# Edge rows of a graph layer: transfers of three chunks behind count steps in place of transfers of nine

## The chip, the core and the metric

The kernel runs on one core of a Trainium2 chip. The core has five engines with queues of their own: TensorE (PE, with its weight loads shown as PEld), VectorE (DVE), ScalarE (ACT), GpSimd (POOL) and SyncE (SP). Here SP computes nothing; it waits on semaphores and issues transfers. The core's 16 DMA engines carry the transfers of all queues. The metric is the device time of the kernel in microseconds (us).

## What is computed

6250 nodes carry 64 features; 206250 edges, sorted by destination, carry 64 features each. Every node is normalized and clipped at zero, every edge adds its source node's row to its own row, the sums go to the destination nodes, and a two-layer network follows.

```python
def _L0_gnn_ref(node_feat, edge_feat, src, dst, W1, b1, W2, b2):
    msg = node_feat[src] + edge_feat
    agg = jax.ops.segment_sum(msg, dst, num_segments=node_feat.shape[0])
    h = jax.nn.relu(agg @ W1 + b1)
    return h @ W2 + b2
h = jnp.maximum(_layernorm(x, axis=-1), 0.0)
x = x + _L0_gnn_ref(h, edge_attr_64, src, dst, L0_gnn_W1, L0_gnn_b1, L0_gnn_W2, L0_gnn_b2)
```

## The kernel before, in words

The nodes are cut into 49 tiles of 128, worked in 25 pairs (`DTS`; the last pair has one tile; `LAST` is 24). All of it is written out by hand: each engine has one program, in a fixed order, and waits on semaphores that the others raise.

The node part. For each pair GpSimd gathers rows of `dst` (L489) so that VectorE can find where a node's edges begin (`count_below`, L626), and then gathers each node's sources (`gather_slots`, L509). VectorE turns them into one-hot rows in batches (`hots`, L675), five batches a pair. TensorE multiplies these into counts, how often each source row belongs to each node (`count`, L831). A batch is cut into three count steps, so a full pair has 15 steps (`STEPS`), and `step_index(j, u)` numbers them through; the last matmul of a step raises the semaphore `counted`. ScalarE copies each step's counts out of PSUM (L407).

TensorE's program runs over j. In turn j it makes the counts of pair j in five rounds of three steps (steps 0 to 2, 3 to 5, and so on), and between them the sums of pair m = j - 1 from the counts made a turn earlier (`high_sums` L844, `low_sums` L852).

The edge part. The edges of a tile lie in one range of 18 chunks (`CK`) of 256 edges. SP loads the range into one of four buffers, `edges[t % 4]`, with 576 KB in each of two transfers (`load_edges`, L279). TensorE multiplies it with a one-hot table of destinations (`edge_sums`, L866, 72 matmuls a tile): in turn j round 1 does the first tile of pair j - 1 and round 3 the second one. Its first matmul waits for the buffer's semaphore `edges_in`, its last raises `edges_done`.

SP's order in turn j: it loads the numbers where the pair's ranges begin, then the pair's rows of `dst` (`load_dst_rows`, L284), for which GpSimd waits in `make_rel`; then the edges of both tiles; in turn 2 also a last column of `dst` and a store of the normalized rows (`h_rows`, L329), which are for a fallback path; and last the finished output rows of pair j - 2 (`store_rows`, L291), behind a wait for VectorE's `rows_added`. Ahead of the edges of tile t it waits until tile t - 4 is used up (`edges_done`, L277). Since each turn of SP ends with that store, SP runs with TensorE's turns, about one pair of edges ahead.

Of the kernel before, what the change touches and what calls it, by code (L numbers as in the profile page):

```python
# [6 lines left out]
def build_gnn_layer(nc, x, src, dst, edge, w1, b1, w2, b2, out):  # L7
# [26 lines left out]
    CK, KK, W = 18, 2, 24  # L34
    CHUNK = P * KK
    RANGE = CK * CHUNK
    SLOT_EDGES = 4
    TILES_E = CK * KK

    BATCH = 26  # L40
    ROUNDS, STEPS = 5, 15
# [21 lines left out]
    def step_index(j, u):  # L63
        return STEPS * j + u
# [10 lines left out]
    def tiles_in(j):  # L75
        return 2 if j < LAST else 1
# [11 lines left out]
    with ctx:  # L88
        def sb(name, shape, dt=f32):
            return ctx.enter_context(nc.sbuf_tensor(name, shape, dt))  # L90
# [4 lines left out]
        def sem(name):  # L95
            return ctx.enter_context(nc.semaphore(name))
# [5 lines left out]
        arena = [counts[b][:, :, :].rearrange("p s q -> p (s q)") for b in range(2)]  # L102
        edges = [sb(f"edges{b}", [P, CK, KK * F]) for b in range(SLOT_EDGES)]
        e_hot = [sb(f"e_hot{b}", [P, TILES_E, W]) for b in range(2)]
        lo_hot = [sb(f"lo_hot{b}", [P, BATCH, P], bf16) for b in range(2)]
# [128 lines left out]
        hots_made, counted, copied = sem("hots_made"), sem("counted"), sem("copied")  # L234
        dst_rows_in = [sem("dst_rows_in0"), sem("dst_rows_in1")]
        rel_made, rel_turned, rel_copied, e_hots = sem("rel_made"), sem("rel_turned"), sem("rel_copied"), sem("e_hots")
        edges_in = [sem(f"edges_in{b}") for b in range(SLOT_EDGES)]
        edges_done, sums_done = sem("edges_done"), sem("sums_done")
# [9 lines left out]
        with nc.Block() as block:  # L248
# [11 lines left out]
            def _(sp):  # L260
# [11 lines left out]
                        for rows in last_groups:  # L272
                            sp.dma_start(x_sb[rows, NT - 1, :], x[(NT - 1) * P:N, :][rows, :]).then_inc(x_in[s], 16)

                def load_edges(t, first):
                    if t >= SLOT_EDGES:
                        sp.wait_ge(edges_done, t - SLOT_EDGES + 1)  # L277
                    for c in range(0, CK, CK // 2):
                        sp.dma_start(edges[t % SLOT_EDGES][:, c:c + CK // 2, :],  # L279
                                     edge[bass.ds(first + c * CHUNK, RANGE // 2), :].rearrange(  # L280
                                         "(c p k) f -> p c (k f)", p=P, k=KK)).then_inc(edges_in[t % SLOT_EDGES], 16)

                def load_dst_rows(j, h, first):
                    sp.dma_start(dst_rows[j % 2][h * CK:(h + 1) * CK, :],  # L284
                                 dst[bass.ds(first, RANGE)].rearrange("(c e) -> c e", e=CHUNK)
                                 ).then_inc(dst_rows_in[j % 2], 16)
# [11 lines left out]
                def load_weights():  # L298
                    sp.dma_start(w1_sb[0:F, :], w1[:, :]).then_inc(w_in, 16)
                    sp.dma_start(w1_sb[F:2 * F, :], w1[:, :]).then_inc(w_in, 16)  # L300
                    sp.dma_start(w2_sb[:, :], w2[:, :]).then_inc(w_in, 16)
                    sp.dma_start(b1_col[:, :], b1[:].rearrange("(p o) -> p o", o=1)).then_inc(w_in, 16)
                    sp.dma_start(b2_all[:, :], b2[:].rearrange("(o f) -> o f", o=1).to_broadcast([P, F])).then_inc(w_in, 16)

                for j in range(DTS):
                    if j < LAST:
                        sp.wait_ge(r0_made, j + 1)
                        _, firsts = nc.values_load_multi_w_load_instructions(
                            r0_i[0:1, 2 * j:2 * j + 2], engines=[mybir.EngineType.SP], min_val=0, max_val=E - RANGE,
                            skip_runtime_bounds_check_because="held to the last range of edges")  # L310
                    else:
                        firsts = [E - RANGE]
                    if j >= 2:
                        sp.wait_ge(rel_made, j - 1)
                    for h in range(tiles_in(j)):
                        load_dst_rows(j, h, firsts[h])
                    if j == 0:
                        load_weights()
                        sp.wait_ge(matched, 1)
                    for h in range(tiles_in(j)):  # L320
                        load_edges(2 * j + h, firsts[h])
                    if j == 2:
                        with nc.allow_non_contiguous_dma(reason="the first dst of each following row"):
                            sp.dma_start(dst_sb[0:ROWP - 1, PER:PER + 1],
                                         dst[PER:E].rearrange("(p e) -> p e", e=PER)[:, 0:1]).then_inc(next_in, 16)
                        sp.dma_start(dst_sb[ROWP - 1:ROWP, PER:PER + 1],
                                     dst[E - 1:E].rearrange("(p e) -> p e", e=1)).then_inc(next_in, 16)
                        sp.wait_ge(h_made, SLICES)
                        sp.dma_start(h_dram.rearrange("(t p) f -> p t f", p=P), h_sb[:, :, :]).then_inc(h_out, 16)  # L329
                    if j >= 2:  # L330
                        store_rows(j - 2)
# [455 lines left out]
            def _(pe):  # L787
# [69 lines left out]
                def edge_sums(m, h, tiles):  # L857
                    t = 2 * m + h
                    for i in tiles:
                        c, k = i // KK, i % KK  # L860
                        if i == 0:
                            pe.wait_ge(edges_in[t % SLOT_EDGES], 32 * (t // SLOT_EDGES + 1))
                            pe.wait_ge(e_hots, t + 1)
                        low = h * P + lows[m // LAST][c]
                        half = slice(k * F, (k + 1) * F)
                        last = nc.tensor.matmul(sum_ps[m % 2][half, low:low + W],  # L866
                                                edges[t % SLOT_EDGES][:, c, k * F:(k + 1) * F], e_hot[h][:, i, :],
                                                start=False, stop=False, skip_group_check=True)
                        if i == TILES_E - 1:
                            last.then_inc(edges_done, 1)  # L870
# [26 lines left out]
                for j in range(DTS + 1):  # L897
                    m, f = j - 1, j - 2
                    for v in range(ROUNDS):
# [9 lines left out]
                        if m >= 0:  # L909
# [14 lines left out]
                            if v % 2 == 1 and v // 2 < tiles_in(m):  # L924
                                edge_sums(m, v // 2, range(TILES_E))
                            if LOW[v] < LOW[v + 1]:
# [191 lines left out]
```

## Time and profile before

| | |
|---|---|
| runs shown, median | 556.48 us (552.56 to 570.27, three runs) |
| the profiled execution | 549.9 us, span 548.1 us |
| VectorE, ScalarE, GpSimd busy | 433.3, 381.3, 290.4 us |
| moved by DMA | 73.65 MB, 134 GB/s over the span |
| edge transfers | 98 of 576 KB |

All rows below come from this one execution. Times in a row are us from the start of the span unless they are marked ns. A busy TensorE is not TensorE at its peak, as matmuls are pipelined and their ends are modelled. A wait is put down to the event that came last; "issue" is a wait for nothing that the profile shows. SPq is SP's queue, where an entry's length is the time that issuing the transfer took, not the transfer itself.

### The profile page before, as it was taken

The numbers are of one execution on the slowest core, as the hardware profiler recorded it, in microseconds if no ns is written. First come the engines' busy times: TensorE is split into PE (matmuls) and PEld (weight loads), VectorE is DVE, ScalarE is ACT, GpSimd is POOL, SyncE is SP. The second block draws the span as 40 slices with busy tenths as digits, with TensorE's granted clock in tenths as the row PEclk, the third lists the DMA queues.
The fourth block names the chain that finished last, engine by engine and source line by source line (L and its number), as shares of the span: only waits on it lengthen the run. The fifth ranks groups of instructions, "written<-read, shape, count | busy, mean of one in ns | idle before, by whom it ended". The sixth has DMA issues, their size and how long they took to land.

```text
span 548.1 us, 27591 instructions
## 1 busy us (share of the span) xinstructions
PE 471.3 (86%) x12541; PEld 418.1 (76%) x12541; DVE 433.3 (79%) x531; ACT 381.3 (70%) x481; POOL 290.4 (53%) x223
## 2 busy tenths in 40 slices
PE   1013987998999999998999999999999999999994
PEld 1003775887999889987978888888888888898884
DVE  4999876886988898886887788779679679769741
ACT  3747773875887787777767678768668667877720
POOL 4489996672696656753663454554445445206000
PEclk9999997999999999999999999999899899999997
DMA  9666093661664366356246446545534534633300
GB/s 201 169 187 201 19 249 74 186 174 44 182 191 116 111 179 171 98 145 183 83 135 180 107 112 180 144 110 145 154 109 136 161 110 124 193 100 95 96 7 10
DMA packets 139627, 73.65 MB, mean 134 GB/s; under 512 B 23645, under 2 KB 137551, under 8 KB 139383
## 3 DMA queue, kind: packets, MB, share of 16 engines
q1 hardware_dynamic: 136105, 65.30, 43.3%
q0 software_dynamic: 3168, 4.90, 3.2%
q8 instruction: 100, 1.64, 1.2%
q10 hardware_dynamic: 234, 1.65, 0.9%
q14 instruction: 20, 0.16, 0.1%
HBM read 66.98 MB, written 4.86 MB: 131 GB/s over the span
## 4 chain that ended last, share of the span: by engine, by line
PE 79%; POOL 7%; DMA 6%; issue 4%; ACT 2%; DVE 1%; SPq 0%; ACTq 0%; DVEq 0%; POOLq 0%
PE sum_ps L844 24%; PE sum_ps L866 19%; PE count_ps L831 17%; PE sum_ps L852 12%; POOL ell L509 4%; DMA g<-in_dst,row_i 3%; PE sum_ps L881 3%; PE sum_ps L888 3%; POOL g L489 2%; DMA comb_rows<-counts 1%; PE sum_ps L816 1%; DMA dst_sb<-in_dst 1%; ACT counts L343 1%; ACT counts L345 1%; POOL r_f L496 1%
## 5 line engine op out<-in xcount | busy, mean ns | idle before, releaser
L407 ACT CAST counts<-count_ps 128x882 bf16<-128x882 f32 (+2 forms) x369 | 327.7, 977 | 88.6 <-PE count_ps L831 84.4
L675 DVE TENSOR_TENSOR lo_hot<-iota_lo,codes 128x3328 bf16<-128x3328 bf16 (+3 forms) x123 | 230.2, 1871 | 70.3 <-PE count_ps L831 33.6
L509 POOL DMA_INDIRECT ell<-comb_rows,ell_idx x50 | 100.5, 2010 | 103.4 <-DVE ell_idx L647 67.7
L844 PE MATMUL sum_ps<-counts,h_parts 128*128 128x256 bf16 (+1 forms) x1225 | 147.4, 280 | 0.0
L831 PE MATMUL count_ps<-hi_hot,lo_hot 64*128 64x49 bf16 x6256 | 118.2, 184 | 30.5 <-DVE hi_hot L675 15.4
L831 PEld LDWEIGHTS count_ps<-hi_hot,lo_hot 64*128 64x128 bf16 x6256 | 99.7, 94 | 51.2 <-issue 30.0
L844 PEld LDWEIGHTS sum_ps<-counts,h_parts 128*128 128x128 bf16 x1225 | 119.8, 101 | 20.7
L489 POOL DMA_INDIRECT g<-in_dst,row_i x49 | 98.0, 2001 | 60.5 <-DVE e_hot L689 44.2
L866 PE MATMUL sum_ps<-e_hot,edges 128*64 128x24 f32 x3528 | 113.1, 217 | 3.4 <-issue 3.4
L866 PEld LDWEIGHTS sum_ps<-e_hot,edges 128*64 128x64 f32 x3528 | 107.7, 138 | 6.3 <-issue 3.7
L675 DVE TENSOR_TENSOR hi_hot<-iota_hi,codes 128x1300 bf16<-128x1300 bf16 (+3 forms) x123 | 102.0, 830 | 0.0
L852 PE MATMUL sum_ps<-counts,h_parts 128*64 128x256 bf16 (+1 forms) x1225 | 76.9, 271 | 1.9 <-issue 1.7
L520 POOL TENSOR_SCALAR rel_rows<-dst_rows,tile_base 36x256 f32<-36x256 int32 (+1 forms) x25 | 49.7, 1990 | 49.0 <-DMA dst_rows<-in_dst 48.5
L852 PEld LDWEIGHTS sum_ps<-counts,h_parts 128*64 128x64 bf16 x1225 | 63.0, 110 | 4.6 <-issue 3.7
L689 DVE TENSOR_TENSOR e_hot<-win_tab,rel_sb 128x864 f32<-128x864 f32 x49 | 52.4, 1068 | 5.9 <-ACT rel_sb L381 5.9
L381 ACT COPY rel_sb<-sum_ps 128x72 f32<-128x72 f32 (+1 forms) x25 | 5.7, 227 | 33.9 <-PE sum_ps L816 33.9
L805 PE MATMUL sum_ps<-ident_b,ell 128*128 128x128 bf16 x25 | 5.6, 224 | 21.6 <-DVE hi_m L661 21.6
L390 ACT COPY agg_sb<-sum_ps 128x256 f32<-128x256 f32 (+1 forms) x25 | 9.2, 368 | 18.3 <-PE sum_ps L852 18.3
L528 POOL TENSOR_TENSOR x_sb<-x_sb,b_all 128x128 f32<-128x128 f32 (+1 forms) x25 | 20.6, 826 | 1.6
L805 PEld LDWEIGHTS sum_ps<-ident_b,ell 128*128 128x128 bf16 x25 | 2.8, 112 | 22.1 <-issue 19.3
L372 ACT COPY codes<-sum_ps 128x512 bf16<-128x512 bf16 x25 | 14.8, 593 | 5.5 <-PE sum_ps L806 5.5
L881 PE MATMUL sum_ps<-agg_sb,w_sb 128*128 128x256 f32 (+1 forms) x50 | 17.3, 427 | 0.8 <-ACT agg_sb L390 0.8
(107 smaller groups left out, 205.8 us busy)
## 6 DMA issues: line engine op xcount, KB each, us to landing
edges<-in_edge_attr SPq DMA_DIRECT2D x98, 576.0 KB
h_rows<-h_sb SPq DMA_DIRECT2D x1, 1568.0 KB
x_sb<-in_x SPq DMA_DIRECT2D x4, 384.0 KB, 10.4
out<-o_sb SPq DMA_DIRECT2D x24, 64.0 KB
comb_rows<-counts ACTq DMA_DIRECT2D x1, 1443.8 KB
dst_rows<-in_dst SPq DMA_DIRECT2D x49, 18.0 KB
ell<-comb_rows,ell_idx POOLq DMA_INDIRECT x50
g<-in_dst,row_i POOLq DMA_INDIRECT x49
```

Of the source, the lines that this page charges most:

```text
L407: nc.scalar.copy(counts[j % 2][:, :, 0:2 * half].rearrange("p s (h i) -> p h s i", h=2)[:, :, :, first + a:first + b], count_ps[u % 3][:, ...
L489: nc.gpsimd.indirect_dma_start(out=g2[j % 2][:, h, :], out_offset=None, in_=dst.rearrange("(r e) -> r e", e=STEP), in_offset=bass.Indirect ...
L509: nc.gpsimd.indirect_dma_start(out=ell[j % 2][0:rows, h, :, :].rearrange("p s w -> p (s w)"), out_offset=None, in_=comb_dram[:, :], in_off ...
L520: nc.gpsimd.tensor_scalar(rel_rows[j % 2][0:n * CK, :], dst_rows[j % 2][0:n * CK, :], float(2 * j * P), tile_base[0:n * CK, 0:1], ALU.subt ...
L528: nc.gpsimd.tensor_tensor(x_sb[:, tiles, :], x_sb[:, tiles, :], bc(b2_all[:, :].rearrange("p (o f) -> p o f", o=1), [P, tiles_in(f), F]), ...
L675: return nc.vector.tensor_tensor(out_ap.rearrange("p i (a t) -> p i a t", t=2), bc(table_ap.rearrange("p (o a t) -> p o a t", o=1, t=2), [ ...
L689: nc.vector.tensor_tensor(e_hot[h][:, :, :].rearrange("p (c k) w -> p c k w", k=KK), bc(win_tab[:, m // LAST, :, :].rearrange("p c (o w) - ...
L831: last = nc.tensor.matmul(count_ps[u % 3][:, h, i * NT:(i + 1) * NT], lo_hot[n % 2][rows, a + i, :], hi_hot[n % 2][rows, a + i, 0:NT], sta ...
L844: nc.tensor.matmul(sum_ps[m % 2][:, 0:cols], parts[:, s, 0:2 * F], counts[m % 2][:, s, 0:cols], start=(s == 0), stop=False, skip_group_che ...
L852: last = nc.tensor.matmul(sum_ps[m % 2][half, 0:cols], parts[:, s, 2 * F:3 * F], counts[m % 2][:, s, 0:cols], start=False, stop=False, ski ...
L866: last = nc.tensor.matmul(sum_ps[m % 2][half, low:low + W], edges[t % SLOT_EDGES][:, c, k * F:(k + 1) * F], e_hot[h][:, i, :], start=False ...
L881: nc.tensor.matmul(hid_ps(f)[:, 0:cols], w1_sb[:, :], agg_sb[:, 0:cols], start=True, stop=True).then_inc(hid_made, 1)
```

## The change

A tile's 18 chunks are sent in six transfers of three chunks (192 KB) in place of two of nine (576 KB). From pair 2 on each of the six waits for a count step of its own: those of a pair's first tile for steps 9 to 14 of the pair before, those of its second tile for steps 0 to 5 of the pair itself. The wait for the free buffer stays. `edges_in` now counts six transfers a tile, so the matmul's wait is for 96 in place of 32 a use.

```diff
+    PIECE = 3
+    PIECES = CK // PIECE
...
-                def load_edges(t, first):
+                def load_edges(j, h, first):
+                    t = 2 * j + h
                     if t >= SLOT_EDGES:
                         sp.wait_ge(edges_done, t - SLOT_EDGES + 1)
-                    for c in range(0, CK, CK // 2):
-                        sp.dma_start(edges[t % SLOT_EDGES][:, c:c + CK // 2, :],
-                                     edge[bass.ds(first + c * CHUNK, RANGE // 2), :].rearrange(
+                    for q in range(PIECES):
+                        if j >= 2:
+                            spread = step_index(j, q) if h == 1 else step_index(j - 1, STEPS - PIECES + q)
+                            sp.wait_ge(counted, spread + 1)
+                        c = q * PIECE
+                        sp.dma_start(edges[t % SLOT_EDGES][:, c:c + PIECE, :],
+                                     edge[bass.ds(first + c * CHUNK, PIECE * CHUNK), :].rearrange(
                                          "(c p k) f -> p c (k f)", p=P, k=KK)).then_inc(edges_in[t % SLOT_EDGES], 16)
...
                     for h in range(tiles_in(j)):
-                        load_edges(2 * j + h, firsts[h])
+                        load_edges(j, h, firsts[h])
...
-                            pe.wait_ge(edges_in[t % SLOT_EDGES], 32 * (t // SLOT_EDGES + 1))
+                            pe.wait_ge(edges_in[t % SLOT_EDGES], 16 * PIECES * (t // SLOT_EDGES + 1))
```

Only SP's program gets other rows; the order on the other engines is the same. In SP's turn for pair 2, before, from the first edge transfer to the first output store (`edges0` and `edges1` are the buffers of the two tiles):

```order
L279 ISA [waits edges_done]
L279 DMA edges0<-in_edge_attr_64 128x9x128
...
L279 DMA edges1<-in_edge_attr_64 128x9x128
L324 DMA dst_sb<-in_dst 124x1
L326 DMA dst_sb<-in_dst 1x1
L329 DMA h_rows<-h_sb 128x49x64 [waits h_made]
L291 DMA out_0<-o_sb0 128x2x64 [waits rows_added]
```

The same place after, where the lines are numbered higher by seven:

```order
L286 ISA [waits counted,edges_done]
L286 DMA edges0<-in_edge_attr_64 128x3x128
L286 ISA [waits counted]
...
L286 DMA edges1<-in_edge_attr_64 128x3x128
L331 DMA dst_sb<-in_dst 124x1
L333 DMA dst_sb<-in_dst 1x1
L336 DMA h_rows<-h_sb 128x49x64 [waits h_made]
L298 DMA out_0<-o_sb0 128x2x64 [waits rows_added]
```

The store of h stood behind four transfers without a count wait; it now stands behind twelve, each with one.

In SP's turn for a later pair, before, from the indices to the output store:

```order
L284 DMA dst_rows0<-in_dst 18x256
L279 ISA [waits edges_done]
L279 DMA edges0<-in_edge_attr_64 128x9x128
...
L279 DMA edges1<-in_edge_attr_64 128x9x128
L291 DMA out_0<-o_sb0 128x2x64 [waits rows_added]
```

And after:

```order
L291 DMA dst_rows0<-in_dst 18x256
L286 ISA [waits counted,edges_done]
L286 DMA edges0<-in_edge_attr_64 128x3x128
...
L286 DMA edges1<-in_edge_attr_64 128x3x128
L298 DMA out_0<-o_sb0 128x2x64 [waits rows_added]
```

The indices stand ahead of all edge transfers as before, the output store behind all of them; between the two there are twelve transfers and twelve waits in place of four and two.

## Rows read from the trace of the kernel before

**Rows 1.** The page's first part: busy us, share of the span, instructions.
```profile
PE 471.3 (86%) x12541; PEld 418.1 (76%) x12541; DVE 433.3 (79%) x531; ACT 381.3 (70%) x481; POOL 290.4 (53%) x223
```

**Rows 2.** The page's chain that ended last, by engine.
```profile
PE 79%; POOL 7%; DMA 6%; issue 4%; ACT 2%; DVE 1%; SPq 0%; ACTq 0%; DVEq 0%; POOLq 0%
```

**Rows 3.** Stretches: length, busy us of each engine, PEclk, DMA share, GB/s.
```profile
0.00:90.00 90.00, 37.29 (x1020) 32.24 (x1020) 71.29 (x91) 54.99 (x55) 67.01 (x59) 0.99 0.64 166
90.00:245.00 155.00, 150.22 (x4100) 134.76 (x4101) 134.12 (x160) 117.75 (x152) 99.50 (x66) 0.98 0.50 141
245.00:470.00 225.00, 214.48 (x5631) 189.20 (x5630) 179.60 (x211) 164.40 (x212) 112.15 (x91) 0.98 0.48 135
```

**Rows 4.** Waits of TensorE from 90 us on: total us, times, longest.
```profile
PE count_ps L831 <- issue: 12.0, 28, 1.5
```

**Rows 5.** Timeline of SP's queue in one steady pair: start, us.
```profile
154.35 5.78 SPq L279 DMA_DIRECT2D edges<-in_edge_attr  x4
170.10 0.39 SPq L291 DMA_DIRECT2D out<-o_sb  x1
```

**Rows 6.** Stretches of the same pair.
```profile
156.00:165.00 9.00, 9.00 (x248) 8.18 (x243) 8.78 (x10) 8.74 (x12) 7.99 (x5) 1.00 0.90 264
165.00:169.00 4.00, 4.00 (x127) 3.62 (x124) 4.00 (x7) 2.88 (x4) 1.38 (x1) 1.00 0.06 13
```

**Rows 7.** The line of the edge transfers: ns min/median/max, first and last start.
```profile
L279 SPq DMA_DIRECT2D edges<-in_edge_attr x98: 372/449/1848, 32.7 to 507.3; - x98
```

**Rows 8.** Waits of SP's queue: total us, times, longest.
```profile
SPq L291 <- DVE o_sb L701: 265.8, 24, 16.6
```

**Rows 9.** Timeline of TensorE in the same pair.
```profile
158.90 0.82 PE L831 MATMUL count_ps<-hi_hot,lo_hot 64*128 64x49 bf16 x50
...
165.86 0.84 PE L831 MATMUL count_ps<-hi_hot,lo_hot 64*128 64x49 bf16 x52
...
167.22 2.29 PE L866 MATMUL sum_ps<-e_hot,edges 128*64 128x24 f32 x72
```

**Rows 10.** Timeline of GpSimd and VectorE at the start; in brackets idle time before.
```profile
62.78 1.81 POOL L509 DMA_INDIRECT ell<-comb_rows,ell_idx  x1 [0.30 <-issue]
66.72 0.48 DVE L661 SCALAR_TENSOR_TENSOR hi_m<-ell,node_f 128x64 bf16<-128x64 f32 x2 [2.19 <-DMA ell<-comb_rows,ell_idx]
68.26 11.85 POOL L489 DMA_INDIRECT g<-in_dst,row_i  x1 [0.30 <-issue]
86.97 0.29 DVE L626 TENSOR_TENSOR below<-g,node_f 128x132 bf16<-128x132 int32 x1 [7.69 <-DMA g<-in_dst,row_i]
```

**Rows 11.** Timeline of SP's queue at the start.
```profile
66.92 7.17 SPq L279 DMA_DIRECT2D edges<-in_edge_attr  x4
...
76.38 0.39 SPq L329 DMA_DIRECT2D h_rows<-h_sb  x1
```

**Rows 12.** A stretch of the start.
```profile
76.00:80.00 4.00, 2.32 (x69) 1.83 (x66) 3.28 (x3) 3.52 (x5) 4.00 (x1) 1.00 1.20 318
```

**Rows 13.** Timeline of TensorE at the start, and one row from a later burst.
```profile
79.01 0.33 PE L831 MATMUL count_ps<-hi_hot,lo_hot 64*128 64x49 bf16 x12 [1.68 <-issue]
...
82.52 0.97 PE L831 MATMUL count_ps<-hi_hot,lo_hot 64*128 64x49 bf16 x52
...
87.25 1.35 PE L866 MATMUL sum_ps<-e_hot,edges 128*64 128x24 f32 x40 [2.12 <-issue]
90.19 1.26 PE L831 MATMUL count_ps<-hi_hot,lo_hot 64*128 64x49 bf16 x52 [1.59 <-DVE hi_hot L675]
...
199.88 0.47 PE L831 MATMUL count_ps<-hi_hot,lo_hot 64*128 64x49 bf16 x23 [1.07 <-issue]
```

**Rows 14.** The page's DMA queues: packets, MB, share of 16 engines.
```profile
q8 instruction: 100, 1.64, 1.2%
```

**Rows 15.** Stretches: one pair of the early form, one of the late form.
```profile
151.50:169.70 18.20, 18.20 (x528) 16.53 (x520) 16.38 (x20) 14.66 (x19) 14.18 (x9) 1.00 0.53 150
325.40:345.00 19.60, 18.83 (x524) 16.88 (x518) 16.02 (x19) 14.69 (x19) 10.03 (x9) 1.00 0.50 140
```

## Prediction, made before the changed kernel ran

> **What bounds the kernel now.** I read the busy shares first, then the chain that ended last, then stretches, then TensorE's waits. TensorE is busy 471.3 us of a 548.1 us span [rows 1], and 79% of the chain is its own work [rows 2]. The stretches [rows 3] split that share: up to 90 us TensorE works 37.29 us, while tables, gathers and first counts are made; from 90 to 470 us it works 150.22 of 155 and 214.48 of 225. So from 90 us on only TensorE's own gaps are left to win. In that part its largest wait names no engine and no edge transfer: 12.0 us of "issue" in 28 gaps in the count matmuls [rows 4]. Edge rows are never late. What their transfers can cost is the delay that they put on other traffic, and that is what the change can touch.
>
> In a steady pair of tiles (about 18.2 us) SP issues the next pair's four edge transfers from 154.35 to 160.13, and at 170.10 the finished output rows [rows 5]. The DMA engines then run at 264 GB/s, 90% busy, from 156 to 165 us, and at 13 GB/s from 165 to 169 [rows 6]: a burst and a hole.
>
> **The change, part by part.**
>
> *More, smaller transfers.* Four of 576 KB a pair become twelve of 192 KB, 128 rows of three chunks each; the bytes are the same. An edge issue takes SP 372 ns at least, 449 in the median, 1848 at most [rows 7]. The shortest are those behind an empty queue, and the released pieces come in threes with gaps between, so I take the median: 12 x 0.449 = 5.4 us a pair. SP has room: 265.8 us in 24 waits stand before its output stores [rows 8], 11 us a pair. The part costs nothing while that lasts; it begins to cost when an issue takes 18.2/12 = 1.5 us.
>
> The Trainium skill ("DMA: Bandwidth & Descriptors", Rules for kernel authors) speaks against this: it asks for 1 MiB or more a transfer. By that page's fixed 2 us a transfer (section on the anatomy of one DMA), twelve laid end to end would take about 29 us, an estimate, and exceed a pair. The four transfers of now overlap instead: 2304 KB pass in the 9 us of the burst, and a fixed part of each that lay end to end would show as holes in it.
>
> *The waits.* Pieces of a pair's first tile wait for steps 9 to 14 of the pair ahead, those of the second for steps 0 to 5 of its own. In TensorE's rows, steps 12 to 14 run from 158.90 and steps 3 to 5 from 165.86 to 166.70 [rows 9]. So twelve pieces go out in four threes over about 12 us in place of 6. Behind the last piece on SP's queue stand the output rows (170.10) and then the next indices: 3.4 us to spare, against 3 x 0.449 = 1.3 us of issue. The edge sums at 167.22 [rows 9] read the pair before; those that read these pieces run 18 us later, so a landing has over 15 us. The waits cost nothing in steady pairs. The old wait for a free buffer stays and is met earlier than the new ones.
>
> *The start.* Here the largest single loss lies. VectorE ran dry at 79.28 and waited 7.69 us, to 86.97, for a gather of GpSimd [rows 10]. That gather's issue began at 68.26 and lasted 11.85 us, to 80.11; the landing came 6.9 us behind it. A gather that ended at 64.59 with few transfers beside it landed by 66.72, 2.1 us behind [rows 10]. Between lie the second pair's edge transfers (SP from 66.92) and behind them the 1568 KB store of h from 76.38 [rows 11]; the DMA engines move 318 GB/s from 76 to 80 us [rows 12]. After the change that pair's last three pieces wait for steps 3 to 5, which ran from 82.52 (52 count matmuls ahead of the 84.00 edge sums), and the store is queued behind them, so it starts at about 85. With the same issue end, 80.11, the gather then lands at about 82.2, and VectorE gains 86.97 - 82.2 = 4.7 us. TensorE gains it only as far as it is free: it lost 1.68 us before 79.01, 2.12 us before 87.25 and 1.59 us before 90.19 [rows 13], the last one alone for VectorE. If the first two stay, the gain is 1.6 us; if they go, 4.7. They lie in the loaded stretches, so they should shrink; but the store of h now runs over 85 to 93 us, across TensorE's next work, and can bring back a gap like the 2.12. I take 3.0, with 0 and 4.7 as ends.
>
> The 11.85 us issue itself I leave as it is: it ends 0.8 us after VectorE ran dry, so I put it to VectorE's work and not to the transfers. If the full queue held it, the landing would come before 79.28 and the 4.7 would be all of 7.7 for VectorE, still at most 5.4 for TensorE (1.68 + 2.12 + 1.59).
>
> *Gaps in bursts.* TensorE stops in the middle of a row of count matmuls for 1.07 us before 199.88 [rows 13], inside a burst, with no semaphore to wait for. The queue named "instruction" carries 100 packets, 1.64 MB [rows 14]: 16 KB each, and over 2 x 12541 TensorE instructions [rows 1] 65 bytes apiece. So it is most likely TensorE's code, and a packet of it late behind edge rows stops the engine. From 90 to 470 us TensorE is idle 4.8 + 10.5 = 15.3 us [rows 3]; 8.5 of them belong to the gaps of the next part (11 pairs x 0.77), so about 7 remain for this kind. With bursts cut into threes of 576 KB (at 264 GB/s 2.2 us, then a pause) fewer code packets should meet a long queue: I take half, 3.5 us, ends 0 and 7. The Trainium skill ("Runtime: NRT & Kernel Launch", Instruction fetch mechanics) calls the fetch mostly hidden; by it this term is nothing and the sum 546.9; that is a part of rival (a).
>
> *Gaps with gathers.* From 245 us on most pairs last 19.6 us in place of 18.2, TensorE busy 18.83 and 18.20 of them [rows 15]: the long ones have two short "issue" gaps in a row of counts, while GpSimd issues a gather and VectorE is idle. That is in the hole before a burst, with no edge rows under way. The change aims at none of this, but a shift of VectorE against TensorE by half a microsecond may turn pairs from one form to the other: the 225 us behind 245 hold at most eleven long ones; if all became short, 11 x 1.4 = 15 us less; if as many others became long, 15 more. I take 0.
>
> **Sum.** The profiled execution took 549.9 us (span 548.1, 1.8 around it). 549.9 - 3.0 - 3.5 = 543.4, a ratio of 0.988. The runs shown have a median of 556.48, 6.6 above this execution; by the ratio it becomes 549.9. I forecast the middle of both, 547.
>
> **Rivals.**
> (a) Nothing reaches the end: TensorE is the bound, the start gap is given back by the store of h, code packets are as late as before. For it: TensorE is 97% busy from 90 to 245. Time: 553 to 559.
> (b) More falls away than I count: with fewer disturbances the pairs stay in their 18.2 us form. Time: 547 - 15 and some of the half left above, 530 to 538. Against it: nothing ties that form to edge traffic.
> (c) Slower: the hole is filled. Steps 3 to 5 release 576 KB into the stretch 165 to 169, where the DMA engines are nearly empty and TensorE runs edge sums and counts, its fastest flow of instructions. If each pair there pays a gap as the 1.07 us before 199.88, 22 pairs pay 24 us: 571. From 0.5 us a pair it decides (11 us, 2%). Against it: one three is over in 2.2 us.
> (d) Slower: issues do not shrink with the piece. At the 1848 ns of the longest, 12 make 22.2 us, SP overruns a pair by 4.0 us, 22 pairs by 88: 635. From 1.5 us an issue it decides. Against it: the median 449, with the queue full at times. The page named first would come to this place as well, with transfers laid end to end.
>
> **Chances.** My forecast, 538 to 553: 0.50. (a) 0.22. (b) 0.18. (c) 0.07. (d) 0.03. A measurement of this kernel can tell about 2% from no change, that is 545.4 and 567.6. Faster by over 2%: all of (b) and 0.15 of my own case, 0.33. Slower: 0.08 of (c) and (d), as a small (c) stays inside. Same: 0.59. The range 534 to 560 leaves out about half of (b) and all of (c) and (d), 0.2.
>
> **What the next profile would show.** Right: SP's edge issues in four threes a pair, near 0.45 us each; no DMA stretch of 9 us near 264 GB/s in a pair, and more than 100 GB/s in the old hole; VectorE's wait for the gather near 3 us in place of 7.69, and the store of h after 84 us; "issue" gaps of about 1 us in counts fewer. Wrong: TensorE waits for edges, GpSimd waits longer for indices, output stores issued later against the counts, or new gaps in the edge sums of each pair's first tile. The forecast fails most easily through the pairs' two forms, which no term of it foresees.

## The result, and the profile after

The changed kernel takes 529.6 us in the median of ten runs (525.66 to 541.8); the kernel before, beside it on the same chip, 559.15 us (545.53 to 570.27, ten runs). The ratio is 0.9598, 95% interval 0.9523 to 0.9673. The profiled execution took 523.52 us, its span 521.8 against 548.1. The intervals here and below leave out runs over 1.5% above the quickest of the same kernel, so where one run of the kernel before was much quicker than the rest, the ratio lies nearer to 1 than that of the medians.

The page after: busy us of the engines (share of the span, instructions), TensorE's granted clock in 40 slices, and the chain by engine.

```profile
PE 459.9 (88%) x12541; PEld 412.5 (79%) x12541; DVE 435.2 (83%) x531; ACT 381.3 (73%) x481; POOL 309.0 (59%) x223
...
PEclk9999999899999999999999999999999999999998
...
PE 87%; DVE 6%; issue 3%; ACT 1%; DMA 1%; SPq 0%; DVEq 0%
```

TensorE does the same 12541 matmuls in 11.4 us less busy time than in [rows 1], and the chain is 87% TensorE, where GpSimd and DMA held 13% of it in [rows 2]. The clock is below full in one slice ahead of the last (91 to 104 us).

Stretches after (length, busy us of PE, PEld, DVE, ACT, POOL, PEclk, DMA share, GB/s): the three of [rows 3], then the two of [rows 6] at the same place in a turn (the edge sums that began at 167.22 there begin at 214.34 here, 47.12 us later).

```profile
0.00:90.00 90.00, 41.98 (x1149) 36.39 (x1151) 77.63 (x100) 58.20 (x60) 68.91 (x62) 1.00 0.63 158
90.00:245.00 155.00, 152.55 (x4227) 137.78 (x4229) 135.24 (x156) 122.62 (x158) 101.27 (x69) 0.99 0.56 151
245.00:470.00 225.00, 221.75 (x6125) 199.38 (x6123) 193.01 (x229) 177.22 (x231) 130.17 (x88) 1.00 0.54 146
...
203.12:212.12 9.00, 9.00 (x248) 8.18 (x243) 8.74 (x9) 8.74 (x12) 7.29 (x4) 1.00 0.59 167
212.12:216.12 4.00, 4.00 (x126) 3.62 (x124) 4.00 (x7) 2.88 (x4) 1.39 (x1) 1.00 0.76 200
```

Burst and hole are gone: 167 and 200 GB/s stand where [rows 6] had 264 and 13. In the last stretch TensorE is idle 3.3 us, against 10.5 in [rows 3].

To place the 26.3 us, cut both traces into TensorE's turns, each from 0.27 us behind the start of the hidden layer's first matmul to the same point in the next turn: turns 1 and 2, then turns 3 to 22. The first two rows are the kernel before, the other two the changed one.

```profile
79.54:125.10 45.56, 39.88 (x1017) 34.78 (x1017) 33.34 (x41) 29.30 (x39) 31.63 (x25) 0.93 0.56 153
125.10:515.99 390.89, 376.64 (x10149) 335.45 (x10149) 321.48 (x376) 292.69 (x380) 198.17 (x148) 0.99 0.48 136
```
```profile
78.18:118.72 40.54, 38.55 (x1017) 34.25 (x1017) 33.52 (x39) 29.66 (x39) 25.49 (x19) 0.96 0.66 175
118.72:489.54 370.82, 366.53 (x10149) 330.39 (x10149) 324.70 (x379) 293.86 (x381) 224.92 (x150) 1.00 0.54 147
```

The start gave 1.4 us (79.54 to 78.18) and the first two turns 5.0. The other 20.1 us come from twenty steady turns, half of it as a fall in idle time (14.25 to 4.29 us) and half as a fall in busy time for the same 10149 matmuls (376.64 to 366.53). Of the 21 turns 2 to 22, 15 lasted 19 us or more before and 3 do after; most of the rest last 18.1 to 18.7.

What a long turn is shows in two timelines (start, us, engine, line, out and in, count, idle before). First the kernel before, with the gather of a pair's sources (ell) that GpSimd issues in two halves, beside the counts of round 2:

```profile
282.21 2.52 POOL L509 DMA_INDIRECT ell<-comb_rows,ell_idx  x1 [2.98 <-DVE ell_idx L647]
285.03 0.95 POOL L509 DMA_INDIRECT ell<-comb_rows,ell_idx  x1 [0.30 <-issue]
...
284.71 0.60 PE L831 MATMUL count_ps<-hi_hot,lo_hot 64*128 64x49 bf16 x33
285.57 0.24 PE L831 MATMUL count_ps<-hi_hot,lo_hot 64*128 64x49 bf16 x5 [0.26 <-issue]
286.30 0.37 PE L831 MATMUL count_ps<-hi_hot,lo_hot 64*128 64x49 bf16 x14 [0.48 <-issue]
```

Then a short turn of the changed kernel:

```profile
269.67 3.08 POOL L516 DMA_INDIRECT ell<-comb_rows,ell_idx  x1 [2.98 <-DVE ell_idx L654]
273.05 0.94 POOL L516 DMA_INDIRECT ell<-comb_rows,ell_idx  x1 [0.30 <-issue]
...
271.94 1.13 PE L838 MATMUL count_ps<-hi_hot,lo_hot 64*128 64x49 bf16 x52
273.01 2.27 PE L851 MATMUL sum_ps<-counts,h_parts 128*128 128x256 bf16 x17
```

In both the two issues follow each other by 0.30 us. Before, the first one started 2.50 us ahead of the counts and lasted 2.52, so the second ran its 0.95 us inside them; the 52 matmuls took 1.96 us. After, the first started 2.27 us ahead and lasted 3.08, so the second began when the counts were done (1.13 us). The two forms thus differ by 0.23 us in the start of the first issue and by 0.56 us in its length; why it lasts longer in the one is not shown.

Waits after: TensorE's from 90 us on, then those of SP's queue.

```profile
PE count_ps L838 <- issue: 3.2, 12, 0.5
```
```profile
SPq L286 <- PE count_ps L838: 78.0, 58, 2.3
...
SPq L298 <- DVE o_sb L708: 52.9, 24, 14.7
```

The gaps of [rows 4], 12.0 us, are down to 3.2. TensorE waits nowhere for edges. SP's wait of [rows 8] ahead of the output stores shrank from 265.8 to 52.9 us, as the new waits come first.

### The profile page after: what moved, and what is told of

Its sections match the earlier page's. It is cut to its first block, busy times and chain, and to the rows that moved or that the text cites. A ratio compares the mean times of both kernels' runs of the same rounds, so it can differ in the third digit from the quotient of the medians.

```text
span 521.8 us, 28216 instructions
## 1 busy us (share of the span) xinstructions
PE 459.9 (88%) x12541; PEld 412.5 (79%) x12541; DVE 435.2 (83%) x531; ACT 381.3 (73%) x481; POOL 309.0 (59%) x223
## 4 chain that ended last, share of the span: by engine, by line
PE 87%; DVE 6%; issue 3%; ACT 1%; DMA 1%; SPq 0%; DVEq 0%
PE sum_ps L851 26%; PE sum_ps L873 21%; PE count_ps L838 18%; PE sum_ps L859 14%; PE sum_ps L888 3%; PE sum_ps L895 3%; DVE lo_hot L682 1%; PE sum_ps L823 1%; DMA dst_sb<-in_dst 1%; ACT counts L414 1%; DVE h_sb L579 1%; DVE mean L577 1%; DVE var L585 1%; DVE counts L644 1%; DVE counts L607 1%
## 5 line engine op out<-in xcount | busy, mean ns | idle before, releaser
L682 DVE TENSOR_TENSOR lo_hot<-iota_lo,codes 128x3328 bf16<-128x3328 bf16 (+3 forms) x123 | 230.6, 1875 | 49.2 <-PE count_ps L838 25.8
L516 POOL DMA_INDIRECT ell<-comb_rows,ell_idx x50 | 121.1, 2423 | 94.1 <-DVE ell_idx L654 60.5
L851 PE MATMUL sum_ps<-counts,h_parts 128*128 128x256 bf16 (+1 forms) x1225 | 141.1, 272 | 0.2
L851 PEld LDWEIGHTS sum_ps<-counts,h_parts 128*128 128x128 bf16 x1225 | 115.9, 98 | 18.3 <-issue 0.9
L838 PE MATMUL count_ps<-hi_hot,lo_hot 64*128 64x49 bf16 x6256 | 113.5, 183 | 18.4 <-DVE hi_hot L682 10.4
L838 PEld LDWEIGHTS count_ps<-hi_hot,lo_hot 64*128 64x128 bf16 x6256 | 97.2, 94 | 36.2 <-issue 21.8
L496 POOL DMA_INDIRECT g<-in_dst,row_i x49 | 89.4, 1824 | 41.5 <-DVE e_hot L696 25.1
L682 DVE TENSOR_TENSOR hi_hot<-iota_hi,codes 128x1300 bf16<-128x1300 bf16 (+3 forms) x123 | 104.5, 849 | 0.0
L859 PEld LDWEIGHTS sum_ps<-counts,h_parts 128*64 128x64 bf16 x1225 | 64.3, 112 | 3.8 <-issue 2.1
L527 POOL TENSOR_SCALAR rel_rows<-dst_rows,tile_base 36x256 f32<-36x256 int32 (+1 forms) x25 | 47.3, 1890 | 33.2 <-DMA dst_rows<-in_dst 32.2
L535 POOL TENSOR_TENSOR x_sb<-x_sb,b_all 128x128 f32<-128x128 f32 (+1 forms) x25 | 27.3, 1097 | 1.6
## 6 DMA issues: line engine op xcount, KB each, us to landing
h_rows<-h_sb SPq DMA_DIRECT2D x1, 1568.0 KB, 10.1
```

The source lines that it names most:

```text
L496: nc.gpsimd.indirect_dma_start(out=g2[j % 2][:, h, :], out_offset=None, in_=dst.rearrange("(r e) -> r e", e=STEP), in_offset=bass.Indirect ...
L516: nc.gpsimd.indirect_dma_start(out=ell[j % 2][0:rows, h, :, :].rearrange("p s w -> p (s w)"), out_offset=None, in_=comb_dram[:, :], in_off ...
L527: nc.gpsimd.tensor_scalar(rel_rows[j % 2][0:n * CK, :], dst_rows[j % 2][0:n * CK, :], float(2 * j * P), tile_base[0:n * CK, 0:1], ALU.subt ...
L535: nc.gpsimd.tensor_tensor(x_sb[:, tiles, :], x_sb[:, tiles, :], bc(b2_all[:, :].rearrange("p (o f) -> p o f", o=1), [P, tiles_in(f), F]), ...
L682: return nc.vector.tensor_tensor(out_ap.rearrange("p i (a t) -> p i a t", t=2), bc(table_ap.rearrange("p (o a t) -> p o a t", o=1, t=2), [ ...
L838: last = nc.tensor.matmul(count_ps[u % 3][:, h, i * NT:(i + 1) * NT], lo_hot[n % 2][rows, a + i, :], hi_hot[n % 2][rows, a + i, 0:NT], sta ...
```

## The experiments

All times are medians over a kernel's runs, beside those of the kernel before in the same session (E1 to E4, E5 to E9 and E10 to the last row are three sessions). "Long" counts turns of 19 us or more among turns 2 to 22 of the profiled execution; "g issue" is GpSimd's issue of the second g gather near 68 us, the 11.85 us of [rows 10].

| kernel | us (range) | kernel before | ratio, 95% | long | g issue |
|---|---|---|---|---|---|
| E1 six pieces, no count waits | 534.6 (528.82-546.09) | 557.6 | 0.9892, 0.9749-1.0035 | 7 | 1.46 |
| E2 two halves with count waits | 542.06 (537.72-555.54) | 557.6 | 1.0033, 0.9953-1.0114 | 12 | 12.55 |
| E3 change in pair 2 only | 552.38 (547.05-559.39) | 557.6 | 1.021, 1.0097-1.0323 | 18 | 0.95 |
| E4 change in all but pair 2 | 531.77 (525.63-542.25) | 557.6 | 0.9793, 0.9668-0.9917 | 7 | 12.49 |
| E5 before + gather held | 529.96 (526.92-531.48) | 552.74 | 0.9717, 0.9645-0.9789 | 3 | 12.46 |
| E6 after + gather held | 521.64 (517.24-522.79) | 552.74 | 0.9565, 0.9491-0.964 | 0 | 11.88 |
| E7 before, a ninth of the edge rows | 553.2 (544.69-558.66) | 552.74 | 1.0056, 0.9894-1.0219 | 19 | 1.32 |
| E9 after + gather held + h in six | 520.02 (516.59-521.3) | 552.74 | 0.9539, 0.9469-0.9609 | 0 | 1.47 |
| E10 after + gather held later | 520.71 (519.49-521.8) | 554.19 | 0.9419, 0.9364-0.9473 | 1 | 1.33 |
| E11 before + gather held + h in six | 526.05 (523.95-528.25) | 554.19 | 0.9523, 0.9461-0.9586 | 2 | 12.34 |
| E12 E1 + gather held + h in six | 523.72 (519.11-526.24) | 554.19 | 0.9474, 0.9405-0.9543 | 0 | 12.29 |
| the changed kernel again | 524.25 (520.39-526.4) | 554.19 | 0.9495, 0.944-0.955 | 0 | 12.16 |

For E1 to E4 the ratios and the medians disagree: by the ratios E1 and E2 are no change and E3 is slower, by the medians all four are faster, and only E4 is faster by both. So these four times alone decide little.

**E1 to E4: which part of the change.** Theory A: the spread in time does it; B: the size does it; A1: the start and the steady pairs gain apart; A2: the start sets what the later pairs do.

E1:
```diff
-                        if j >= 2:
+                        if False:
                             spread = step_index(j, q) if h == 1 else step_index(j - 1, STEPS - PIECES + q)
```

> Six transfers of 192 KB a tile as in the change, but no count wait: SP sends them in a row. Theory A (the spread in time does it): the DMA engines are again about 90% busy for 9 us of a pair, VectorE waits about 7 us for a gather before 90 us, and the time is within 1% of before (ratio 0.99 to 1.005). Theory B (the size does it, since other queues get their turn between small transfers): most of the gain stays, ratio 0.96 to 0.97.

E2:
```diff
-    PIECE = 3
+    PIECE = 9
...
-                            spread = step_index(j, q) if h == 1 else step_index(j - 1, STEPS - PIECES + q)
+                            spread = step_index(j, 3 * q) if h == 1 else step_index(j - 1, STEPS - 6 + 3 * q)
```

> Two transfers of 576 KB a tile as before, each behind a count step: steps 9 and 12 of the pair ahead, 0 and 3 of its own. The same bytes are released in the same four rounds as in the change. Theory A: the whole gain stays, ratio 0.955 to 0.97. Theory B: little of it, 0.985 to 1.0.

E3 and E4 (the matmul's wait counts along):
```diff
+                    if j != 2:      # E4: if j == 2
+                        for c in range(0, CK, CK // 2):
+                            sp.dma_start(edges[t % SLOT_EDGES][:, c:c + CK // 2, :],
...
+                        return
```

> The change for pair 2 alone, all other pairs as before. Theory A1 (the start and the steady pairs each have their own gain): about 5 us are gained by the counts of pair 2 round 2 (85.1 in place of 90.2 us), and 5 to 7 in all; ratio about 0.99, and pairs of 19.4 us and more remain from about 245 us on. Theory A2 (the start upsets the phase of all later pairs): nearly the whole gain, ratio 0.96 to 0.97, most pairs 18.1 to 18.5 us.

> The change for all pairs but pair 2, which is sent as before. Theory A1: the start is as before (VectorE waits about 7.7 us for a gather, counts of pair 2 round 2 at 90 us), the steady pairs are those of the change; 15 to 20 us of the 26 remain, ratio 0.965 to 0.975. Theory A2: hardly any gain, ratio 0.99 to 1.0, with pairs of 19.4 us and more.

By medians the size alone is worth 23.0 us and the spread alone 15.5, where the whole change had 29.6 in its own session. Neither A nor B carries it, and the two do not add. The start alone is worth 5.2, the rest without it 25.8; together 31.0, which would fit A1, but the ranges of all four overlap that of the kernel before (537.83 to 567.19). What orders all four, with both kernels, is the number of long turns in the profiled execution against that execution's own time: 18, 15, 12, 7, 7 and 3 long turns (E3, before, E2, E4, E1, after) at 553.8, 549.9, 537.7, 533.7, 530.3 and 523.5 us. So the question became what makes a turn long.

**E5 to E7, E9: the gather or the burst.** Theory G: a gather issue inside the counts of round 2 makes the turn long. Theory B from here on: the bursts of edge rows do, and the gather's place is only a sign of it.

E5, and E6 the same in the changed kernel:
```diff
                     for h in range(2):
+                        if h == 1 and j >= 4:
+                            pool.wait_ge(counted, step_index(j - 2, 8) + 1)
                         rows = HALF if j == LAST and h == 1 else P
```

> The kernel before with one wait more: from pair 4 on GpSimd holds its second ell gather of a pair until count step 8 of the pair that is two ahead is done, so that its issue no longer falls into the count steps of round 2, where the long pairs of before show two short gaps of TensorE. The edge transfers stay two of nine chunks. Theory G (the place of that gather's issue alone makes a pair long): the later pairs go from 19.4 to about 18.2 us, some 11 to 14 of them, so 12 to 18 us less than the kernel before, in the trace no pair of about 19.5 us after pair 5. Theory B (the bursts of edge rows themselves hold TensorE up, by late code and late small transfers, and the gather's place is only a sign of it): within 4 us of the kernel before.

> The changed kernel with the same wait ahead of GpSimd's second ell gather. Theory G: the three pairs of 19.2 to 19.65 us that its trace still has (302 to 361 us) shrink to 18.4, so 2 to 4 us less than the changed kernel, about 526 us. Theory B: no difference to the changed kernel (within 2 us), since there is no burst left to take away.

E7:
```diff
-                        sp.dma_start(edges[t % SLOT_EDGES][:, c:c + CK // 2, :],
-                                     edge[bass.ds(first + c * CHUNK, RANGE // 2), :].rearrange(
+                        n = CK // 2 if t < SLOT_EDGES else 1
+                        sp.dma_start(edges[t % SLOT_EDGES][:, c:c + n, :],
+                                     edge[bass.ds(first + c * CHUNK, n * CHUNK), :].rearrange(
```

> The kernel before, but from tile 4 on each of the two edge transfers of a tile brings one chunk instead of nine (the other eight ninths of the edge rows are not loaded anew, so the edge sums are computed from rows that are left in the slots). The counts of transfers, waits and instructions stay as they were; the bursts are gone. It gives the floor of what edge traffic costs. Theory B: the time falls to or below that of the changed kernel, 515 to 530 us, with no pair above 18.8 us, no code wait over 1 us at the start, and a GpSimd gather issue near 70 us of 1 to 2 us instead of 11.85 us. Theory G: the small transfers do not move the gather's issue, so the long pairs stay and only the start gains, about 5 to 8 us: 548 to 553 us.

E9 (E6 and, in SP's program, the following; the waits for the store count six transfers along):
```diff
+    H_PIECES, H_TILES = 6, 9
...
-                        sp.dma_start(h_dram.rearrange("(t p) f -> p t f", p=P), h_sb[:, :, :]).then_inc(h_out, 16)
+                    if 2 <= j < 2 + H_PIECES:
+                        lo, hi = (j - 2) * H_TILES, min(NT, (j - 1) * H_TILES)
+                        sp.dma_start(h_dram.rearrange("(t p) f -> p t f", p=P)[:, lo:hi, :],
+                                     h_sb[:, lo:hi, :]).then_inc(h_out, 16)
```

> A version that may beat both: the changed kernel with the wait ahead of GpSimd's second ell gather, and with the h rows stored in six transfers of nine tiles' rows, one in each of turns 2 to 7, instead of one of 1.6 MB in turn 2. If the new waits of the changed kernel near 95 us (1.71 us of TensorE without a releaser, 5.34 us of GpSimd for the rows of dst, 3.41 us at half clock) come from the h rows, they go: 4 us less than the changed kernel, about 522 to 525 us with the pin. If they come from the edge transfers beside them, it stands with the run with the pin alone.

E5 leaves every edge transfer of the kernel before as it was, adds one wait, and gains 22.8 us by medians, with ranges that do not touch: that is more than G's 12 to 18. Three turns of 19.2 to 19.8 us are left. A turn of the short form, the gather behind the counts (GpSimd, then TensorE):

```profile
259.69 3.08 POOL L511 DMA_INDIRECT ell<-comb_rows,ell_idx  x1 [2.98 <-DVE ell_idx L649]
263.17 2.48 POOL L511 DMA_INDIRECT ell<-comb_rows,ell_idx  x1 [0.40 <-PE count_ps L833]
...
261.52 0.84 PE L833 MATMUL count_ps<-hi_hot,lo_hot 64*128 64x49 bf16 x52
262.29 2.90 PE L846 MATMUL sum_ps<-counts,h_parts 128*128 128x256 bf16 x25
```

E7 is the counterpart; it leaves out most edge rows, so its sums are not those of the task. Its stretch of 225 us moves 31 GB/s, and still TensorE is busy for 215.51 us with 5621 matmuls, as in [rows 3] (214.48, 5631). Below it one of its turns, GpSimd and then TensorE:

```profile
245.00:470.00 225.00, 215.51 (x5621) 189.93 (x5620) 180.33 (x214) 164.70 (x213) 111.85 (x89) 0.97 0.13 31
```
```profile
270.78 2.40 POOL L510 DMA_INDIRECT ell<-comb_rows,ell_idx  x1 [2.98 <-DVE ell_idx L648]
273.49 0.94 POOL L510 DMA_INDIRECT ell<-comb_rows,ell_idx  x1 [0.30 <-issue]
...
273.16 0.58 PE L832 MATMUL count_ps<-hi_hot,lo_hot 64*128 64x49 bf16 x32
274.04 0.24 PE L832 MATMUL count_ps<-hi_hot,lo_hot 64*128 64x49 bf16 x5 [0.29 <-issue]
274.79 0.38 PE L832 MATMUL count_ps<-hi_hot,lo_hot 64*128 64x49 bf16 x15 [0.52 <-issue]
```

Theory B falls: with the bursts gone 19 of 21 turns are long, and the time of 553.2 us is no better than before. So heavy edge traffic is not needed for a long turn. G did not foresee all of it either: it expected 5 to 8 us from the start and the 11.85 us issue unmoved, and the issue lasted 1.32 us, as B had named. Which delay brings the gather into the counts more often with less traffic was not traced. E7's waits from 90 us on are gaps in the counts again, more than the 12.0 us of [rows 4]:

```profile
PE count_ps L832 <- issue: 15.7, 39, 0.5
```

E6 and E9 have no long turn. E6 did better than the 526 us expected: in one session its range (517.24 to 522.79) and E5's (526.92 to 531.48) do not touch, so with the gather held the edge pieces and their waits are together worth 8.3 us, a part of it E5's three long turns. E9's 520.02 came below its 522 to 525, 1.6 us under E6, with ranges that overlap; that the h rows in six transfers gain anything is not shown by times. In E9's trace TensorE has no gap like the 1.71 us at 94.78, and GpSimd waits 0.75 us for the rows of `dst` there in place of 5.34. That would fit the h rows; but E6, which stores them at once, has no gap over 0.43 us there either and waits 3.84 us.

**E10 to E12, and the changed kernel again.** E10 was to put the gather into the counts, the positive test of G. Theory C: the held gather helped by something else.

```diff
                     for h in range(2):
+                        if h == 0 and j >= 4:
+                            pool.wait_ge(edges_done, 2 * (j - 3) + 1)
```

> The changed kernel with the opposite wait: from pair 4 on GpSimd holds its first ell gather of a pair until the edge sums of half 0 of the pair being summed are done, so that its issue begins exactly where the count steps of round 2 begin. Edge transfers as in the changed kernel. Theory G (a gather issue inside these count steps makes the pair long): the 20 or so pairs of 18.1 to 18.7 us become 19.2 to 19.7 us, with gaps of TensorE of some 0.3 and 0.5 us in the counts of each, and the time rises by 18 to 26 us over the changed kernel, about 545 to 552 us, back to the kernel before, with no burst of edge rows in it. Theory C (the wait of the two runs before helped by something else, for instance by keeping GpSimd off the rows of dst): within 5 us of the changed kernel.

```profile
257.80 0.94 POOL L518 DMA_INDIRECT ell<-comb_rows,ell_idx  x1 [5.67 <-PE sum_ps L875]
...
254.72 2.29 PE L875 MATMUL sum_ps<-e_hot,edges 128*64 128x24 f32 x72
256.94 0.84 PE L840 MATMUL count_ps<-hi_hot,lo_hot 64*128 64x49 bf16 x52
257.71 2.90 PE L853 MATMUL sum_ps<-counts,h_parts 128*128 128x256 bf16 x25
```

The expectation missed, because the issue did: it began 0.8 us after the edge sums ended, so it fell 0.1 us into the sums that follow the counts. There a 0.94 us issue costs nothing (2.90 us for the 25 matmuls, as in E5). E10 is thus no test of G's positive side but a second way to keep the counts clear, at 520.71 us; by its time alone, within 5 us of the changed kernel, it cannot tell G from C. An issue put into the counts on purpose was not tried; that side rests on E7 and on the count below.

E11 is the kernel before with E5's wait and E9's store; E12 is E1 with both.

> The kernel before (two edge transfers of nine chunks, no count steps) with the wait ahead of the second ell gather and the h rows in six transfers. It asks whether the change of the edge transfers is needed at all once these two are done. If the start (where the g gather's issue stood 11.85 us beside the edge burst) and the code waits still cost what they cost in the run of the kernel before with the wait alone: 525 to 531 us. If the h rows were the larger part of the start's burst: 519 to 523 us.

> The six transfers of three chunks without count steps, with the wait ahead of the second ell gather and the h rows in six transfers: what the spread in time is worth where the place of the gather is no longer left to chance. If only the size counts: 518 to 522 us, as the version with the count steps (520.0 us). If the spread counts too: 4 us or more above it.

> The changed kernel once more, beside the others on the same chip: 525 to 530 us, with two to five pairs of 19.2 us or more, so that the two versions with the wait can be compared with it in one session.

E11 at 526.05 stays in the first of its two ranges, and its runs do not touch E10's: with the large edge transfers something still costs. E12 at 523.72 against E9's 520.02, from another session, and with a g issue of 12.29 us against 1.47, leaves open whether the count waits are worth something with the gather in place; and E12's range overlaps E11's, so neither half of the change is shown by itself there. The changed kernel again took 524.25 us, just under the 525 to 530 expected, in the profiled execution without a long turn.

**A count over all traces.** From the timelines of all 14 profiled executions (before, after and the table's), between 90 and 480 us, every row of ten or more count matmuls between other work was set against the gather issues that overlap it by over 0.2 us. With no issue beside it, 1 of 857 rows holds gaps over 0.2 us, and a row lasts 0.85 us in the mean. With an issue of 1.0 us or less, 70 of 75 hold gaps, and the row lasts 1.95 us. With issues of 1.0 to 1.6 us, 7 of 20; with longer ones alone, 15 of 487 (0.97 us).

The same traces settle whether the issue or only the place in the row matters. In the 70 rows the first gap starts 0.22 to 0.36 us behind the start of the issue and the second 0.77 to 0.85. In two of the other five (128.37 us before, 110.66 in E5) the second gap comes 0.82 us behind the issue too, and falls just behind the row. And the edge sums, matmuls of 24 columns, stop in the same way where such an issue meets them, four times of four, as here in E3 (GpSimd, then TensorE):

```profile
186.02 0.96 POOL L522 DMA_INDIRECT ell<-comb_rows,ell_idx  x1 [0.31 <-issue]
...
186.77 0.36 PE L879 MATMUL sum_ps<-e_hot,edges 128*64 128x24 f32 x6 [0.39 <-issue]
187.51 1.20 PE L879 MATMUL sum_ps<-e_hot,edges 128*64 128x24 f32 x35 [0.37 <-issue]
```

Beside the sums of 256 columns 1 of 55 such issues has a gap over 0.2 us. So the gaps go with the issue and with matmuls of few columns.

## Where the prediction was right and where it missed

The median of 529.6 us lies 4.4 us under the predicted range of 534 to 560; the ratio of 0.9598, taken of the 556.48 us from which the forecast was worked, gives 534.1, the range's lower end. Either way the time is not near the 547 forecast, and that it came so close to the range is luck: the largest part of the gain is a term that the sum held at 0.

**What bounds the kernel: right.** TensorE's own work, then its own gaps; edge rows are never late, before or after.

**More, smaller transfers, and the waits: right in steady pairs.** They cost nothing, and an issue takes 373 ns in the median against the 449 taken. (That the shortest issues stand behind an empty queue was a misreading: before, one of 373 ns at 176.62 us followed a microsecond at 337 GB/s.) So rival (d) is out, and (c) too: the hole now carries 200 GB/s and TensorE is busy all 4.00 us of it. The rule weighed there, 1 MiB or more a transfer for the most bandwidth (the Trainium skill, "DMA: Bandwidth & Descriptors", Rules for kernel authors), did not decide this time: with the gather held, pieces of 192 KB behind their waits (E6) ran 8.3 us under the halves of 576 KB (E5). Nor did twelve pieces take the 29 us that its fixed part gave as an estimate, as every turn of about 18.1 us takes in twelve. The Trainium skill has that figure for transfers that GpSimd issues ("DMA: Bandwidth & Descriptors", Anatomy of one DMA); SP issues these.

**The start: right in size and path, wrong on the long issue.** 3.0 us were taken (0 to 4.7). By the end of turn 1 the trace after is 4.0 us ahead, the changed kernel's second profile 1.7. The counts that waited for VectorE until 90.19 [rows 13] now start at 85.10. Then a gap of 1.71 us follows that ends at 94.78, as the store of h, issued at 84.61, lands (10.1 us later); the prediction had warned of one there. GpSimd's gather and TensorE in the trace after:

```profile
68.58 1.61 POOL L496 DMA_INDIRECT g<-in_dst,row_i  x1 [0.30 <-issue]
...
85.10 0.84 PE L838 MATMUL count_ps<-hi_hot,lo_hot 64*128 64x49 bf16 x52
...
94.78 0.30 PE L859 MATMUL sum_ps<-counts,h_parts 128*64 128x256 bf16 x1 [1.71 <-issue]
```

The prediction put the 11.85 us issue "to VectorE's work and not to the transfers". That failed: with VectorE's program unchanged, and VectorE busy without a pause beside it, it lasts 1.61 us here; in E7 it lasts 1.32. But it isn't the change that frees it for good, since the same kernel in its second profile has the long form:

```profile
68.48 12.16 POOL L496 DMA_INDIRECT g<-in_dst,row_i  x1 [0.30 <-issue]
82.71 0.30 DVE L633 TENSOR_TENSOR below<-g,node_f 128x132 bf16<-128x132 int32 x1 [2.89 <-DMA g<-in_dst,row_i]
```

That profile tests the term as it was worked, with the long issue in place: the issue ends at 80.64, the gather lands 2.1 us later instead of 6.9, and VectorE waits 2.89 us where about 3 were predicted.

Over the 14 traces that issue takes 0.95 to 1.61 us in six and 11.85 to 12.55 in eight, with nothing between; turn 1 lasts 20.6 us in the mean of the six and 23.9 of the eight. What chooses stays open.

**Gaps in bursts: right in size, as far as the runs tell.** 3.5 us were taken. Of TensorE's 14.2 us of idle time in turns 3 to 22 before, 8.5 are gaps in twelve rows of counts beside a short gather issue (the next term). The other 5.7, the 1.07 us before 199.88 among them, are 2.6 after: 3.1 us less. From E5 to E6 8.3 us go, against 6.5 taken for this term and the start together, but E5's three long turns are some 3 of them. That these gaps are late code is still only argued. The rule that fetch is mostly hidden (the Trainium skill, "Runtime: NRT & Kernel Launch", Instruction fetch mechanics) would put this term at nothing; 3.1 us of 391 are too few to speak against a fetch that is hidden for the most part.

**Gaps with gathers: the step that failed.** The prediction saw both forms of a pair, saw the gather in the gaps, bounded the term at 15 us either way, and then took 0, because "the change aims at none of this". It was worth the larger part of 20.1 us, with eleven turns fewer of 19 us or more. The gaps beside short gather issues fell from 8.5 to 1.7 us in turns 3 to 22, the count matmuls were busy 4.1 us less (94.74 to 90.60), and three stretches of 3.41 us at half the clock, each beginning as such a row ends, became none, which is at most 5.1 us and overlaps the counts a little. Rival (b), given 0.18, is what came, within 1 us of its 530 to 538. The sentence set against it, "nothing ties that form to edge traffic", was wrong: versions that differ in SP's transfers alone have 3 to 19 long turns. E7 shows that even the sign is not what a reader would guess, as least traffic made most long turns. That the changed kernel has 3 and then 0 of them, and E1, E2 and E4 between 7 and 12, suggests that pieces and waits push the same way. By which delay they move the gather stays open.

## What to carry to other kernels

When the turns of a steady loop come in two lengths, find what stands beside the longer one and hold it in place with a wait before tuning anything else: here one semaphore wait ahead of a gather was worth 22.8 us without touching the transfers, and a change that only shifts the phase is worth as much or as little as the phase that it happens to give. The best versions measured hold the gather and send small edge pieces (E6, E9 and E10, 520 to 522 us). Over the changed kernel's 524.25 us, in a session where its profile had no long turn, that is little, and E10's range overlaps it. A term that a prediction can bound at 15 us but not sign belongs in the chances, not in the sum as a zero.

## What was not expected of the hardware

A GpSimd gather issue of 0.94 us stops TensorE's count matmuls (49 columns) for 0.3 and then 0.5 us, and the row lasts 1.1 us longer, though no semaphore ties the two; edge sums (24 columns) stop for 0.2 to 0.4 us twice. The same issue beside the sums of 256 columns costs nothing (E10). What in the issue holds the matmuls was not found.

The same gather's issue takes 0.94 us while VectorE is mostly idle and mostly 2.4 to 3.1 us while VectorE works, and the stretched form seldom stops TensorE (15 rows of 487 above). The Trainium skill ("SBUF — State Buffer", A bandwidth-pool intuition that's wrong) says that GpSimd cannot write a transfer's descriptors while VectorE holds the port that the two share, about 620 ns alone against 3100 beside a copy. The traces agree in kind: 0.94 against 3.08 us.

After such gaps the granted clock can fall to its lower level (1.2 of 2.4 GHz), for 3.41 us each time. Between 90 and 480 us this happened eight times in E7, which has most of these gaps, three times in the kernel before, and never in E9. In the trace after it happened once, at 95.56, behind the 1.71 us gap that ended at 94.78.
